# Other step numbers for three splits and an earlier place for the output sums in VectorE's program

## What was changed

Two step numbers of the low splits of weights change (the first from step 25 to 28, the second from 29 to 30), and that of the low split of the rows (from 26 to 27). In VectorE's loop over the steps, the call that takes a group's sums stands ahead of the jobs of the step instead of behind them.

```diff
-    CUT_W1_AT, LOW_W1_AT = (18, 22), (25, 29)
+    CUT_W1_AT, LOW_W1_AT = (18, 22), (28, 30)
...
-    HALVES_AT = (25, 26)
+    HALVES_AT = (25, 27)
...
                 if g >= 0 and (n - NORM_AT - BACK) % GH == 0 and g % 2 and g < NG - 1:
                     norm_back(g)
+                if n >= GH + NORM_AT and (n - NORM_AT) % GH == 0:
+                    norm_sums((n - NORM_AT) // GH - 1)
                 for job in STEP_MISC[n, 0] + STEP_MISC[n, 1]:
                     if job[0] in BY_DVE:
                         take_misc(job)
-                if n >= GH + NORM_AT and (n - NORM_AT) % GH == 0:
-                    norm_sums((n - NORM_AT) // GH - 1)
                 if n == HALVES_AT[1]:
                     dve.wait_ge(xn_high, 1)
                     nc.vector.tensor_tensor(xn_l[:], xn[:, 0:QT, :], xn_h[:].bitcast(fp32), ALU.subtract
```

## The program it belongs to

```python
def attention(query, key, value, Wq, Wk, Wv, Wo):       # query: layernorm(x); key, value: ctx_1024
    q, k, v = (heads of query @ Wq.T, key @ Wk.T, value @ Wv.T)       # 16 heads of 16
    scores = jnp.einsum('bhqd,bhkd->bhqk', q, k) * SCALE
    scores = jnp.where(causal[None, None], scores, NEG)
    out = jnp.einsum('bhqk,bhkd->bhqd', softmax(scores), v)
    return out.reshape(b, sq, d) @ Wo.T

def ffn(hidden_states, W_router, W1, b1, Wo, bo, ln_gamma, ln_beta):
    x = hidden_states.reshape(-1, H)
    expert_idx = jnp.argmax(x @ W_router, axis=-1)
    h = gelu(jnp.einsum('th,ehi->tei', x, W1) + b1)
    intermediate = jnp.einsum('te,tei->ti', one_hot(expert_idx, E), h)
    y = layer_norm(intermediate @ Wo + bo + x, ln_gamma, ln_beta)
    return y

x = x + attention(layernorm(x), ctx_1024, ctx_1024, ...)
x = x + ffn(layernorm(x), ...)
```

## Where the time went without the edit

| | before |
|---|---|
| median of 3 runs | 253.73 us (249.38 to 255.68) |
| the profiled execution's own time | 247.77 us |
| its span | 246.0 us |
| PE busy | 205.8 us (84%) |
| DVE busy | 168.1 us (68%) |
| ACT busy | 127.7 us (52%) |
| POOL busy | 62.9 us (26%) |
| share of the chain that ended last: PE, DVE, ACT | 55%, 18%, 6% |

### Profiler output for the unedited kernel

One profiled execution on the slowest core, in us unless ns is written; L12 is line 12 of the kernel. 1 busy time (PEld: TensorE's weight loads), 2 busy tenths in 40 slices (PEclk: granted clock), 3 DMA queues, 4 the chain that ended last, 5 costly groups with the idle time before them and its releaser, 6 DMA issues.

```text
span 246.0 us, 4521 instructions
## 1 busy us (share of the span) xinstructions
PE 205.8 (84%) x1543; PEld 147.1 (60%) x1543; DVE 168.1 (68%) x496; ACT 127.7 (52%) x222; POOL 62.9 (26%) x105
## 2 busy tenths in 40 slices
PE   0787989899499995897969899999988999999800
PEld 0333447445244442455516498999988999999800
DVE  2464598998659999577682358888664988754480
ACT  2243543475355654536645666467775676674300
POOL 3664352000301013056010433037000023700073
PEclk9997999999889999999988999999999999999975
DMA  6815578728924046002050148547595333500001
GB/s 170 294 45 178 158 216 201 205 70 243 220 49 124 10 131 172 1 4 85 3 150 0 43 152 247 141 149 239 127 312 161 107 109 108 189 5 0 0 21 64
DMA packets 38557, 30.16 MB, mean 123 GB/s; under 512 B 2216, under 2 KB 37160, under 8 KB 38536
## 3 DMA queue, kind: packets, MB, share of 16 engines
q1 hardware_dynamic: 37336, 26.34, 39.1%
q0 software_dynamic: 1200, 3.55, 4.2%
HBM read 23.49 MB, written 6.30 MB: 121 GB/s over the span
## 4 chain that ended last, share of the span: by engine, by line
PE 55%; DVE 18%; ACT 6%; DMA 5%; POOL 5%; issue 5%; SPq 4%; DVEq 0%; ACTq 0%; POOLq 0%
PE ps L1294 19%; PE ps L1321 8%; PE ps L1119 5%; PE ps L1172 5%; DVE ps L807 4%; PE ps L1133 4%; PE ps L1150 3%; PE ps L1201 3%; DMA aug<-mrow 2%; PE ps L1107 2%; POOL rstd L497 2%; DVE rows_s L767 2%; PE ps L1243 2%; ACT pT L697 2%; DMA w1f<-in_w 2%
## 5 line engine op out<-in xcount | busy, mean ns | idle before, releaser
L807 DVE CUSTOM_DVE_ANT_0 ps<-ps,mask 128x512 f32<-128x512 f32 (+3 forms) x128 | 58.5, 524 | 11.3 <-PE ps L1133 11.0
L1294 PE MATMUL ps<-xsT,w1h 128*128 (+1 forms) x320 | 60.5, 284 | 0.0
L1294 PEld LDWEIGHTS ps<-xsT,w1h 128*128 128x128 f32 x320 | 50.7, 190 | 0.4 <-issue 0.4
L1294 PE MATMUL ps<-xsT,w1l 128*128 (+1 forms) x160 | 45.2, 282 | 0.0
L730 ACT ACTIVATE g_ring<-ps,b1T 128x256 f32<-128x256 f32 (+1 forms) x64 | 30.4, 475 | 25.8 <-PE ps L1294 25.4
L695 ACT ACTIVATE pT<-ps 128x512 f32<-128x512 f32 x32 | 19.1, 596 | 35.7 <-PE ps L1156 35.7
L1150 PE MATMUL ps<-aug 98*128 98x512 bf16 (+3 forms) x128 | 30.1, 311 | 5.9 <-DMA aug<-mrow 2.8
L1294 PEld LDWEIGHTS ps<-xsT,w1l 128*128 128x128 f32 x160 | 30.4, 190 | 0.0
L1133 PE MATMUL ps<-aug 96*128 96x512 bf16 (+3 forms) x128 | 27.4, 303 | 3.3 <-DVE mmax L807 2.9
L697 ACT ACTIVATE pT<-ps 128x768 f32<-128x768 f32 x32 | 25.8, 806 | 1.2 <-PE ps L1156 1.0
L1133 PEld LDWEIGHTS ps<-aug 96*128 96x128 bf16 x128 | 10.2, 97 | 26.5 <-DVE mmax L807 15.1
(11 more groups left out here) (128 smaller groups left out, 338.6 us busy)
## 6 DMA issues: line engine op xcount, KB each, us to landing
w1f<-in_w SPq DMA_DIRECT2D x16, 512.0 KB, 3.8
parts_scratch<-split SPq DMA_DIRECT2D x24, 128.0 KB
aug<-parts_scratch SPq DMA_DIRECT2D x16, 192.0 KB, 3.1
aug<-parts_scratch SPq DMA_DIRECT2D x16, 128.0 KB, 3.2
w1f<-in_w SPq DMA_DIRECT2D x16, 128.0 KB, 3.6
sorted<-by_expert SPq DMA_DIRECT2D x2, 514.0 KB, 6.3
rows_s<-in_x SPq DMA_DIRECT2D x2, 512.0 KB, 6.1
ctxT_s<-in_ctxT SPq DMA_DIRECT2D x2, 512.0 KB, 8.5
```

The source lines that it names most:

```text
L807: last = nc.vector.tensor_tensor_reduce(out=scores, in0=scores, in1=mask[:, SQ - S_LEN[qt]:SQ], scale=1.0, scalar=NEG, op0=ALU.add, op1=AL ...
L1294: last = nc.tensor.matmul(bank, w[:, own, k, :], xsT[b][part][:, k, cols], start=(k == 0 and w is high and part == 0), stop=(k == KC - 1 a ...
```

## Timing with the edit

The kernel now needs 1.6% more time.

The changed kernel took 254.06 us (median of 4 executions, 253.37 to 254.83), the kernel before 252.25 us (median of 4, 249.38 to 255.68), a ratio of 1.016 with an interval of 1.009 to 1.023.

What follows compares the result with a forecast made beforehand. TensorE was taken as the bound, with VectorE setting one of its waits. The terms 1.6 + 0.9 + 0.6 - 0.2 = 2.9 us, off the median of 253.73, gave 250.8 us, range 247.2 to 253.6.

Steps and rivals of the forecast that it cites:

- the 1.6 us go: Ahead of the seventh group's first weighting: TensorE's wait for VectorE's transpose out of the sums bank disappears, 1.6 us gained.
- The clock terms: Without that wait TensorE keeps full clock: 0.9 us gained in the weighting behind it, about 0.6 in following score products.
- The loss term: The second weight split delays VectorE's transpose at 137.16, so TensorE's last weighting loses 0.1 to 0.2 us.

## Afterwards

### Why the prediction was wrong

**What the change did to the time: nothing that can be seen at equal clock.** The forecast was 2.9 us less. The changed kernel's span at a mean granted TensorE clock of 0.922 to 0.924 was 253.6 us and that of the kernel before 253.8; a straight-line fit over all executions puts the changed kernel 0.1 us lower, uncertain by 0.4, and the median time over all of them is 254.7 us for both kernels. The 6.1 us between the two profiled spans go with a lower clock, 0.930 against 0.960 as a mean. It was already lower ahead of everything moved (0.92 against 1.00 from 90 to 112 us), and the first moved instruction started 2.95 us later. The first comparison's 1.6% more is of the same size as such draws of the clock: with only the call moved, which leaves the order of instructions as it was, the kernel took anything from 245.09 to 257.86 us.

**The step that failed: "the 1.6 us go".** The prediction read that TensorE stood 1.61 us for VectorE's transpose out of the sums bank, and that the transpose, done 2.3 us earlier, would free it. The change did free the transpose: it ended 1.3 us before TensorE was ready for the weighting and 2.9 us before TensorE went on. The gap stayed at 1.61 us to the hundredth. The main cause is that TensorE reads three window starts into registers in the same step, right ahead of that weighting, from 125.0 to 127.1 us, and VectorE's transpose ended at 127.03. Two waits lay over each other, and the row named one. With these reads moved from step 28 to step 31, the changed kernel had no gap at all, and the kernel before had one of 1.18 us for the transpose alone. With only the first weight split moved, the transpose was done 1.5 us before TensorE went on, and the gap was 1.71 us.

The time from the start of the sixth group's last weighting to that of the seventh's last shows the same, in the three traces where the whole stretch ran at full clock: 15.07 us with the change (142.30 less 127.23), 14.62 with only the reads moved (140.88 less 126.26), 13.41 with both (138.89 less 125.48). So in these traces the change is worth 1.2 us once the reads are out of the way, and the reads are worth 1.66 us with the change in place. The whole spans are too few to confirm the 1.2: at equal clock the two kernels with late reads differ by 0.4 us, uncertain by about 0.8.

For the instruction that does such a read (TENSOR_LOAD in the rows) the Trainium skill, "DMA: Bandwidth & Descriptors", section "Latency and other measured facts", gives a floor of about 600 ns. The measurement here is lower, and it decides: each read took 0.3 to 0.5 us. From start to start it was 0.75 us (125.0 to 126.5 for three), with register arithmetic and a range assertion between them.

**The clock terms, 0.9 and 0.6 us, fell with the wait.** The prediction took the half clock behind the gap for a result of standing, so both terms hung on the gap going, and it stayed. How firm that link is stays open. In five of the six traces with a gap of 1.61 or 1.71 us, the weighting behind it or the score products after it ran at half clock; in the sixth, one of the changed kernel, the same 1.61 us was followed by a weighting of 1.06 us and products of 0.39 us, full clock. In the two traces with a gap of 1.18 us or none there was no such fall. So the gap does not always bring the fall, and two traces don't show that its absence prevents it. Where the fall comes it costs 1.5 to 1.8 us, which is the size that the prediction gave it: 16.58 us from weighting to weighting in the changed kernel (142.19 less 125.61) and 16.86 in the kernel before (138.92 less 122.06), against 15.07 in the changed kernel with the same gap and no fall.

The Trainium skill, "TensorE: Matmul & The Clock Gate", section "What's actually happening", says that the monitor behind the clock runs free of the kernel's start, so that one kernel shows different counts of slow products at its start from run to run. That one order of instructions had mean clocks from 0.923 to 0.967 here agrees with a clock that the program alone does not settle.

**The loss term, 0.1 to 0.2 us, was 0.02 us.** The second weight split does delay the seventh group's transpose, which started at 141.34, 1.74 us behind the start of the last low-half copy instead of 0.82. But it was done at 142.05, just before the last exponential at 142.12, and TensorE's gap grew from 0.94 to 0.96 us.

**Right:** that the moved call alone changes no order, that the sixth group's transpose is through before TensorE is ready (127.71 against 128.97 us), and that the moved splits are in time for their readers; no new wait for them appeared.

**The range** (247.2 to 253.6 us; measured were 254.06) was centred on a gain that did not come, and too low for a kernel whose middle over 35 executions is 254.7 us.

**Open: what the edits do to the clock.** Of the changed kernel's executions 1 of 16 had a mean clock above 0.94, against 13 of 35 of the kernel before and 7 of 18 of the two kernels with only the call or only the first weight split moved. In all profiles with a low mean the clock was already down to 0.87 to 0.89 between 64 and 90 us, where the instructions are those of the kernel before (0.93 to 0.95 in the profiles with a high mean), which speaks for a draw; it was not shown. The other way round, none of the 14 executions with the register reads in step 31 had a mean clock under 0.929, where 34 of the 69 others had 0.924 or less, and their medians were 250.38 us (the kernel before with late reads) and 251.79 us (the changed one), against 254.69 us for the kernel before beside them. At equal clock only 0.9 and 1.3 us of that are left. The late reads may thus gain more through the clock than through the gap; no run was made to settle it.

### What to carry to other kernels

A row names one releaser for an idle time. Before a wait is priced, list everything the engine's own program has between the two instructions, register reads and assertions too: they aren't counted as busy, and a gap that they fill looks like a wait for another engine. If two waits end within 0.1 us of each other, taking away one leaves most or all of the gap (1.61 us with the transpose early, 1.18 us with the reads late); here both had to go. And where a kernel's time follows its mean granted clock, compare executions at equal clock before a difference of 1 or 2% is put down to an edit, and then count how often each clock occurs, as the edit may change that too.

### What was not expected of the hardware

Three register reads on TensorE's queue took 2.1 us and held its products for 1.6 us in step 28, yet in step 31, where they ran from 136.3 to 138.4 us beside products and an exponential that TensorE waited for anyway, the gap there stayed at 0.96 us. The same order of instructions had mean granted clocks from 0.923 to 0.967 and spans from 243.2 to 254.6 us, 2.4 us for each 0.01 of clock.
